# First pass's tables built inside the unit loop, rows loaded ahead of the experts, padding spread over more row loads, and result sends placed between the last scatters

## The edit

The spans of the first pass end one span earlier (EARLY 7 becomes 6). Its tables are made in units 25 to 28 of the loop, and a second set (`later_tables`, for the last 8 pairs of the first pass and the whole second pass) after the last span. SyncE loads the first 8 rows as soon as the first table is there. The part of the experts' set-up that VectorE does (`prepare`) and the bias rows move into the loop too; the bias is loaded as 8 rows and put in place by three DMAs, not by VectorE on 128 partitions. The 28 zero blocks are spread over 16 row loads. GpSimd's first 8 result sends stand between the 16 scatters of the last span, one behind every second. ScalarE's and VectorE's expert loops become two, since the total count is known later.

```diff
 ENTRIES = 2 * PAIRS
 MAX_TILES = TOKENS // SLOT + ENTRIES
+LATER = PAIRS + 8
 FIELD = 256
...
 ROW_UNITS, SENT_SETS = 12, 5
-EARLY = 7
+EARLY = 6
+FIRST_TILES = sum(SPAN_UNITS[:EARLY + 1]) * UNIT_TILES + PAIRS
+TABLES_AT, BIAS_AT, ROWS_AT = 25, 24, 27
 BASE_AT = {8 + 2 * e: e for e in range(E0)}
 ROUND_AT = {n: e for e, n in enumerate((9, 11, 13, 15, 19, 23, 27, 29))}
-BIAS_AT = 30
 PERMS = ((0, 1, 2, 3, 4, 5, 6, 7), (3, 0, 1, 2, 5, 6, 7, 4), (2, 3, 0, 1, 6, 7, 4, 5), (1, 2, 3, 0, 7, 4, 5, 6),
...
                 sp.sem_inc(rows_ready, 1)
 
             for k in range(RING):
                 i = j * RING + k
-                row = sp.value_load(env.row_table[0:1, bass.ds(i, 1)], min_val=0, max_val=(PAIRS + 1) * REGION - SLOT)
+                row = sp.value_load(env.row_table[0:1, bass.ds((i + base) % (2 * P), 1)], min_val=0, max_val=(PAIRS + 1) * REGION - SLOT)
                 sp.wait_ge(out_ready, i + 1)
                 sp.dma_start(rows[:, k, :], env.xg[bass.ds(row, SLOT), :]).then_inc(landed[k % (RING // 2)], 16)
                 if k > 0:
@@ -435,38 +436,36 @@
             announce(RING - 1)
 
         sp.wait_ge(tables, 1)
-        groups = count(sp, 1, ENTRIES // RING, ROW_TABLE // RING)
-        early = count(sp, 3, PAIRS // RING, MAX_TILES // RING)
+        early = count(sp, 1, PAIRS, FIRST_TILES) // RING
         early_rows(sp)
         group(0, [[]] * RING)
-        group(1, [[p for p in range(PAIRS) if p * RING // PAIRS == k] for k in range(RING)])
-        with sp.Fori(2, early) as j:
+        for j in range(1, 3):
+            group(j, [[p for p in range(PAIRS) if p * 2 * RING // PAIRS == (j - 1) * RING + k] for k in range(RING)])
+        with sp.Fori(3, early) as j:
             group(j, [[]] * RING)
         all_rows(sp)
+        sp.wait_ge(tables, 2)
+        groups = (count(sp, 0, ENTRIES, MAX_TILES) + RING + 1) // RING
         with sp.Fori(early, groups) as j:
-            group(j, [[]] * RING)
+            group(j, [[]] * RING, P - early * RING)
+
+    def send(pool, j, k):
+        wait_apart(pool, out_ready, j * OUTS + k + RING + 1, env.passed)
+        pool.indirect_dma_start(env.yt, bass.IndirectOffsetOnAxis(ap=token[:, k:k + 1], axis=0), result[:, k, :], None,
+                                bounds_check=TOKENS - 1, oob_is_err=False).then_inc(stored[k % LANDINGS], 16)
+        if k >= 2:
+            pool.wait_ge(stored[(k - 2) % LANDINGS], j * (16 * OUTS // LANDINGS) + 16 * ((k - 2) // LANDINGS + 1))
+            pool.sem_inc(result_free, 1)
+        elif not isinstance(j, int):
+            pool.wait_ge(stored[(k - 2) % LANDINGS], j * (16 * OUTS // LANDINGS))
+            pool.sem_inc(result_free, 1)
 
     def experts_gpsimd(pool):
-        pool.wait_ge(tables, 1)
-        pool.sem_inc(result_free, OUTS)
-
-        def send(j, k):
-            wait_apart(pool, out_ready, j * OUTS + k + RING + 1, env.passed)
-            pool.indirect_dma_start(env.yt, bass.IndirectOffsetOnAxis(ap=token[:, k:k + 1], axis=0), result[:, k, :], None,
-                                    bounds_check=TOKENS - 1, oob_is_err=False).then_inc(stored[k % LANDINGS], 16)
-            if k >= 2:
-                pool.wait_ge(stored[(k - 2) % LANDINGS], j * (16 * OUTS // LANDINGS) + 16 * ((k - 2) // LANDINGS + 1))
-                pool.sem_inc(result_free, 1)
-            elif not isinstance(j, int):
-                pool.wait_ge(stored[(k - 2) % LANDINGS], j * (16 * OUTS // LANDINGS))
-                pool.sem_inc(result_free, 1)
-
-        groups = count(pool, 2, ENTRIES // OUTS, MAX_TILES // OUTS + 1)
-        for k in range(OUTS):
-            send(0, k)
+        pool.wait_ge(tables, 2)
+        groups = (count(pool, 0, ENTRIES, MAX_TILES) + OUTS - 1) // OUTS
...
-                send(j, k)
+                send(pool, j, k)
         pool.sem_inc(result_free, OUTS)
         for k in range(LANDINGS):
             pool.wait_ge(stored[k], groups * (16 * OUTS // LANDINGS))
...
@@ -522,15 +521,18 @@
             down(i, 1, pair[1])
 
         pe.wait_ge(tables, 1)
-        pe.wait_ge(low_weights, 2 * E0)
         pe.wait_ge(ready, 3)
         pe.sem_inc(part_ready, 1)
         turn_rows(0)
+        turn_later(pe)
+        weights_ready(pe)
         for e in range(2):
             up(0, e, PAIR_LIST[0][e])
         turn_rows(1)
         for entry in range(ENTRIES):
             pair, following = PAIR_LIST[entry % PAIRS], PAIR_LIST[min(entry + 1, ENTRIES - 1) % PAIRS]
+            if entry == PAIRS:
+                pe.wait_ge(tables, 2)
             if entry % 2 == 0:
                 word = pe.value_load(env.words[0:1, entry // 2:entry // 2 + 1], min_val=0, max_val=FIELD ** 3 - 1)
                 first, final = word % FIELD, word // FIELD % FIELD
...
+        dve.wait_ge(tables, 1)
+        early = count(dve, 1, PAIRS, FIRST_TILES)
+        with dve.Fori(0, early) as i:
+            tile(i)
+        dve.wait_ge(tables, 2)
+        total = count(dve, 0, ENTRIES, MAX_TILES)
+        with dve.Fori(early, total) as i:
+            tile(i)
         for k in range(OUTS - 1):
             i = total + k
             dve.wait_ge(result_free, i + 1)
             dve.tensor_scalar(token[:, bass.ds(i % OUTS, 1)], env.lane, 0.0, float(TOKENS), ALU.mult, ALU.add).then_inc(out_ready, 1)
 
...
-        experts = experts0(nc, env, ctx, tables, low, early_rows, all_rows, pad)
+        def weights_ready(pe):
+            pe.wait_ge(low, 2 * E0)
+            pe.wait_ge(w_loaded, 16 * (E0 + 5))
+
+        def turn_later(pe):
+            pe.wait_ge(counted, 3)
+            pe.transpose(turned[1][0:1, HALF:HALF + P], table[:, 1:2], env.idf[:, :]).then_inc(counted, 1)
+
+        def take_later(dve):
+            dve.wait_ge(counted, 4)
+            dve.tensor_scalar(env.row_table[:, P:2 * P], turned[1][0:1, HALF:HALF + P], float(SLOT), None, ALU.mult).then_inc(tables, 1)
+
+        experts = experts0(nc, env, ctx, tables, weights_ready, early_rows, all_rows, pad, turn_later, take_later)
...
                 sp.wait_ge(w_loaded, 16 * (e + 1))
                 sp.dma_start(raw[:, e, :], a["w_moe0"][e, :, :]).then_inc(w_loaded, 16)
-            sp.wait_ge(sum_ready, rest0 // HALF + 2)
+            sp.wait_ge(sum_ready, rest0 // HALF + 1)
             sp.wait_ge(w_loaded, 16 * (E0 + 1))
-            sp.dma_start(b2, a["b2"].broadcast_to([P, E0 * C])).then_inc(w_loaded, 16)
+            sp.dma_start(b2, a["b2"].rearrange("o (e c) -> (o e) c", e=E0)).then_inc(w_loaded, 16)
+            sp.wait_ge(based, E0 + 1)
+            for k in range(3):
+                sp.wait_ge(w_loaded, 16 * (E0 + 2 + k))
+                sp.dma_start(biasrow[32 * k:32 * k + 1, :, :], parts[k]).then_inc(w_loaded, 16)
             experts.sync(sp)
 
...
                         ranks(c, part)
+                if n == TABLES_AT + 2:
+                    pe.wait_ge(counted, 1)
+                    pe.transpose(spare[0:1, 0:P], table[:, 0:1], env.idf[:, :]).then_inc(counted, 1)
             ranks(SPANS - 1, 0)
             ranks(SPANS - 1, 1)
-            pe.wait_ge(counted, 1)
-            for k in range(2):
-                mm = pe.transpose(turned[0][0:1, k * P:(k + 1) * P], table[:, k:k + 1], env.idf[:, :])
-            mm.then_inc(counted, 1)
+            pe.wait_ge(summed, SPANS + 1)
             experts.tensor(pe)
...
-
-            def bias_rows():
                 link(dve.tensor_tensor(rest, rest, parts[1], ALU.subtract))
                 link(dve.tensor_copy(parts[2], rest))
-                biasrow = W[:, :].rearrange("p (e n) -> p e n", n=WCOLS)[:, :, 4 * H0:4 * H0 + C].bitcast(BF16)
-                link(dve.memset(biasrow, 0.0))
-                for k in range(3):
-                    link(dve.tensor_copy(biasrow[32 * k:32 * k + 1, :, :],
-                                         parts[k][32 * k:32 * k + 1, :].rearrange("p (e n) -> p e n", e=E0)))
+
+            def counts_to_words(words, cums, tiles, out):
+                two = lambda x: x[0:1, :].rearrange("p (a b) -> p a b", b=2)
+                link(dve.scalar_tensor_tensor(words, two(cums)[:, :, 0], float(FIELD + 1), two(tiles)[:, :, 0], ALU.mult, ALU.subtract))
+                link(dve.scalar_tensor_tensor(words, two(cums)[:, :, 1], float(FIELD ** 2), words, ALU.mult, ALU.add))
+                link(dve.tensor_scalar(out, words, -float(FIELD ** 2 + FIELD), None, ALU.add))
+
+            def first_tables():
+                dve.wait_ge(summed, EARLY + 2)
+                link(dve.tensor_scalar(whole1, seen_early[:, :], float(SLOT), None, ALU.max))
+                link(dve.tensor_scalar(whole1, whole1, SLOT.bit_length() - 1, None, ALU.arith_shift_right))
+                link(dve.tensor_copy(tiles1, whole1))
+                dve.scalar_tensor_tensor(full[:, :], seen_early[:, :], float(SLOT), tiles1, ALU.is_ge, ALU.mult)
+                dve.memset(from0[:, 0:1], 0.0)
+                link(dve.tensor_tensor_scan(cum1, tiles1, env.eps[:, 2:3].broadcast_to([P, PAIRS]), 0.0, ALU.add, ALU.add))
```

(150 more changed lines are left out.)

## The computation

```python
# t: 16 images x 32 x 32 pixels as 16384 tokens, C = 128; _ln_t is a layer norm without parameters
def _L0_ffn_ref(x, W_router, W1, b1, W2, b2):          # x = _ln_t(t), E = 8 experts, hidden 512
    logits = x_flat @ W_router
    probs = jax.nn.softmax(logits, axis=-1)
    topk_p, topk_i = jax.lax.top_k(probs, 2)
    topk_p = topk_p / topk_p.sum(axis=-1, keepdims=True)
    combine = (jax.nn.one_hot(topk_i, E) * topk_p[..., None]).sum(axis=1)
    out = jnp.zeros_like(x_flat)
    for e in range(E):
        h = jax.nn.relu(x_flat @ W1[e] + b1[e])
        y = h @ W2[e] + b2[e]
        out = out + combine[:, e:e + 1] * y
    return out.reshape(B, T, C)

x = x + _L0_conv_ref(_ln_c(x), ...)
t = t + _L0_ffn_ref(_ln_t(t), ...)                     # the layer that the change touches
x = x + _L1_conv_ref(_ln_c(x), ...)
t = t + _L1_ffn_ref(_ln_t(t), ...)
```

## Where the time went without the edit

| what | value |
|---|---|
| time, median of 3 runs | 1335.77 us (1333.09 to 1337.9) |
| the profiled execution: time, span | 1334.05 us, 1332.2 us |
| mean granted clock of TensorE | 0.916 |
| PE / DVE / ACT / POOL busy | 1099.8 / 911.0 / 781.0 / 554.4 us |
| TensorE busy by slices of 33.3 us | `6869796885515899999999999937999999974698` |
| GpSimd busy by slices | `0000015655573233333333333343899999993000` |
| granted clock by slices, tenths | `9979998998756999999999999969999999985599` |

### Profiler output for the unedited kernel

The page is one execution under the profiler, slowest core; times in us unless marked ns, Lnnn a source line. Parts: engine busy times, 40 slices in busy tenths (PEclk is TensorE's granted clock), DMA queues, the critical chain, the costliest instruction groups (busy, mean ns, idle before and its releaser), DMA issues. The chain is left out here.

```text
span 1332.2 us, 35015 instructions
## 1 busy us (share of the span) xinstructions
PE 1099.8 (83%) x9969; PEld 738.4 (55%) x9970; DVE 911.0 (68%) x2134; ACT 781.0 (59%) x2043; POOL 554.4 (42%) x406
## 2 busy tenths in 40 slices
PE   6869796885515899999999999937999999974698
PEld 2324344443305899999999989923434444422454
DVE  3653355774563677778777777723999999993677
ACT  5855476975703566666666666626556665632375
POOL 0000015655573233333333333343899999993000
PEclk9979998998756999999999999969999999985599
DMA  6200013231112221111111111121112222102000
GB/s 199 64 1 0 2 39 103 87 99 37 36 47 56 76 54 45 45 45 46 46 44 39 37 36 40 40 66 34 32 32 63 63 63 63 48 32 81 0 1 33
DMA packets 60827, 65.76 MB, mean 49 GB/s; under 512 B 9985, under 2 KB 50573, under 8 KB 60608
## 3 DMA queue, kind: packets, MB, share of 16 engines
q1 hardware_dynamic: 51776, 47.47, 12.3%
q0 software_dynamic: 8960, 17.00, 3.9%
HBM read 37.12 MB, written 28.88 MB: 50 GB/s over the span
## 5 line engine op out<-in xcount | busy, mean ns | idle before, releaser
L555 ACT ACTIVATE Y<-ps 128x256 f16<-128x256 f32 x584 | 217.1, 384 | 137.4 <-PE ps L512 82.5
L592 DVE SCALAR_TENSOR_TENSOR Y<-ps,Y 128x256 f16<-128x256 f32 x584 | 243.2, 422 | 76.5 <-ACT Y L555 63.2
L455 POOL DMA_INDIRECT expert_out<-Y x152 | 149.5, 983 | 328.1 <-DVE Y L611 311.1
L492 PE MATMUL ps<-Y,weights 128*128 128x128 f16 x1168 | 214.7, 221 | 8.0 <-DVE Y L592 6.6
L493 PE MATMUL ps<-Y,weights 128*128 128x128 f16 x1168 | 214.1, 221 | 0.0
L496 PE MATMUL ps<-Y,weights 128*128 128x128 f16 x1168 | 214.0, 221 | 0.0
L510 PE MATMUL ps<-weights,Y 128*128 128x128 f16 x1160 | 210.7, 220 | 2.8
L1048 POOL DMA_INDIRECT dispatched<-d_rows,slot x128 | 130.4, 1019 | 192.2 <-DVE slot L940 107.8
L512 PE MATMUL ps<-weights,Y 128*128 128x128 f16 x1160 | 210.3, 220 | 0.0
L511 PE MATMUL ps<-weights,Y 128*128 128x128 f16 x1160 | 210.3, 220 | 0.0
L1154 POOL TENSOR_TENSOR iv_pool_sum<-iv_pool_sum,iv_pool_part 128x1024 f32<-128x1024 f32 x80 | 188.7, 2359 | 11.8 <-DVE iv_pool_part L1369 3.8
(11 more groups left out here) (311 smaller groups left out, 2314.3 us busy)
## 6 DMA issues: line engine op xcount, KB each, us to landing
Y<-dispatched SPq DMA_DIRECT2D x152, 65.5 KB
X<-x SPq DMA_DIRECT2D x16, 512.0 KB, 4.4
iv_got<-expert_out SPq DMA_DIRECT2D x16, 512.0 KB, 4.3
out<-X SPq DMA_DIRECT2D x16, 512.0 KB, 3.1
Y<-w_moe SPq DMA_DIRECT2D x8, 512.0 KB
expert_out<-Y POOLq DMA_INDIRECT x152
dispatched<-d_rows,slot POOLq DMA_INDIRECT x128
Y<-w_last SPq DMA_DIRECT2D x1, 2048.0 KB
```

What stands on the lines that cost most here:

```text
L455: pool.indirect_dma_start(env.yt, bass.IndirectOffsetOnAxis(ap=token[:, k:k + 1], axis=0), result[:, k, :], None, bounds_check=TOKENS - 1, ...
L492: pe.matmul(out, high, xh, start=True, stop=False)
L555: act.activation(hh[e][:, part_cols[h]], hidden[e][h], ACT.Relu).then_inc(hi_ready[e], 1)
L592: dve.scalar_tensor_tensor(hl[e][:, cols], hidden[e][h], 0.0, hh[e][:, cols], ALU.max, ALU.subtract).then_inc(h_split[e], 1)
```

## Timing with the edit

The edit cost 0.64% of the run time.

| | before | changed |
|---|---|---|
| median | 1331.68 us (31 runs) | 1340.53 us (31 runs) |
| ratio, 95% interval | | 1.0064 (1.005 to 1.0077): slower by 0.6%, clear of the noise |
| span of the profiled execution | 1332.2 us | 1341.5 us |

What follows compares the result with a forecast made beforehand. The prediction took the expert loop to be bound by TensorE. An earlier start (27 us) plus spread padding (4 us) minus added costs (3 us) made 28 us, so 1308 us, between 1299 and 1321.

Steps and rivals of the forecast that it cites:

- The tables and row loads leave the gap: Before the expert loop: tables and first row loads leave TensorE's 19.75 us idle path, so experts start near 386, not 413.
- an earlier start is a gain of 27 us: At the start of the expert loop: experts starting near 386 us instead of 413 counted as 27 us gained.
- the last scatters may end later at no cost: Last span's scatters, with result sends between them: they end later, but their rows are wanted only in the second pass.
- The spread padding gives 4 us: Two expert-loop stretches with the padding: 118 matmuls too few, or 6.9 us, of which 4 us were expected back.
- About 3 us for the rest: Table operations in the unit loop, second loops of ScalarE and VectorE, slower first tiles: a cost of about 3 us.
- The rival, that pairs with too few early rows add filler tiles: Pairs under 128 early rows run filler tiles; ten more take 31 us, giving 1339 us; chance of slower 0.03.

## Afterwards

### Why the prediction was wrong

I forecast 1308 us, 28 us faster; measured were 1340.53 us against 1331.68, a ratio of 1.0064, slower by 8.9 us.

The main cause: the experts start 27.6 us earlier and lose 27.9 us in their first 16 tiles, where GpSimd's back-to-back indirect DMAs (mostly the scatters of the last span) hold up the other engines. Small losses elsewhere then decide the sign.

- **The tables and row loads leave the gap, and the experts start near 386 us: the number is right, the way to it partly luck.** The first expert matmul, which turns tile 0's rows, runs at 385.6 us in place of 413.2. I had put the last slots at 380.6 us and 5 us of later tables behind them, ahead of that matmul. The slots came at 385.4 us, 4.8 us late, the later tables took 3.8 us, and TensorE turned the rows without waiting for them. It waited afterwards: the first matmul on weights runs at 390.97 us, in place of 413.98 before, 23 us earlier. The changed kernel's timeline:

```profile
385.19 0.17 DVE L987 SCALAR_TENSOR_TENSOR slot<-r_pid,r_rank 128x16 uint32<-128x16 f32 x1
...
385.57 0.37 PE L479 MATMUL ps<-Y 128*128 128x128 f16 x2 [3.46 <-issue]
...
388.90 0.22 DVE L1063 SCALAR_TENSOR_TENSOR Y<-Y 128x1 f32<-128x1 f32 x1
389.04 0.28 DVE L598 CAST Y<-ps 127x128 f16<-127x128 f32 x1
...
390.97 0.27 PE L491 MATMUL ps<-Y,weights 128*128 128x128 f16 x1
```

- **That an earlier start is a gain of 27 us: wrong, and this is the step that failed.** It took the experts to run at their usual pace from the start. They overlap with GpSimd's last scatters, and while GpSimd issues indirect DMAs back to back, TensorE, ScalarE and VectorE in their expert loops hardly start an instruction. Tiles 0 to 16 took 85.0 us in place of 57.1, which is the whole head start of 27.6 us. Not all of that is GpSimd's doing: in tile 0 TensorE also waits 4.82 us, until the later tables are there. That the bursts do stop the engines is shown three ways. Twelve added indirect DMAs in one burst, in the middle of the old kernel's loop and on no path of its data, held one tile for 21.0 us in place of 2.9 and made the kernel 1.88% slower. With the first result sends moved back behind the scatters, TensorE ran 6 matmuls in the last 20 us of these, waiting for ScalarE, which had stood 15 us itself, and had the full pace 11 us after their end. And it is not the traffic: with 64 bytes of each row in place of 524 the burst held the tile as long, 21.67 us. Nor is it that GpSimd is busy at all: in a later layer of the kernel before it adds tensors for 149 of 160 us while TensorE is busy for 145 (the columns are the stretch, its length, busy time and instructions of TensorE, its weight loads, VectorE, ScalarE and GpSimd, then the granted clock, the DMA share and GB/s):

```profile
1040.00:1200.00 160.00, 145.40 (x531) 59.98 (x530) 152.81 (x142) 87.08 (x160) 149.13 (x64) 0.98 0.15 49
```

- **That the last scatters may end later at no cost, since their rows are wanted only in the second pass: wrong.** Nobody waited for the rows, true; but the sends among them stretched the scatters to 448 us, and the runs of DMAs that this made fell on tiles: two of six DMAs took tiles 4 and 7 to 10.8 and 11.0 us, one of four took tile 10 to 8.2, in place of 2.9. With the sends behind them, one long stop, with tile 1 at 28.2 us, took the place of the short ones, and the ratio was 1.0036 in place of 1.0064.
- **The spread padding gives 4 us: plausible, but hidden and not shown by itself.** With the sends behind the scatters, tiles 2 to 16 took 43.8 us against 50.0 before, with all the padding in these tiles before and most of it there. That is 6.2 us; in the changed kernel the stops covered it. No run spreads the padding alone.
- **About 3 us for the rest: too little.** Tiles 16 to 146 took 409.7 us in place of 402.2. The split of the passes one span earlier, alone in the old kernel, gives 3.0 of these 7.5 us, no more than such stretches differ without it; the rest stays open. As the stops and the head start cancel, this remainder, with 1.5 us behind the loop, is by the account of the two traces what makes the result slower and not even.
- **The rival, that pairs with too few early rows add filler tiles: did not happen.** Both kernels turn the rows of 147 tiles.

The trace of the kernel before held two warnings. In the first, SyncE had the tables at 393.9 us and issued its first row load at 407.55, though all it waited for had long been done. One of its steps there, two semaphore waits on scatters that had landed, in that trace:

```profile
L706 SPq EVENT_SEMAPHORE  x2: 697/703/709, 399.2 to 400.6; - x2
```

The numbers behind the name are the shortest, median and longest time in ns: 0.7 us for a wait that is already met. SyncE's first two row loads are 6.3 us apart, the next ones, with the scatters out, 1.1 to 1.7 us. I read that 13.7 us gap as latency that moving the tables would hide. By its steps it was the starvation itself, seen on the one engine that had work under the scatters, and moving TensorE's work there put it under the same brake.

The second lies earlier, in the loop over the units. GpSimd scatters back to back from 341.9 to 363.4 us there, and TensorE stands for 9.38 us with nothing to wait for that the profile shows:

```profile
363.64 2.18 PE L758 MATMUL ps<-t_both,X 128*128 128x136 f32 x8 [9.38 <-issue]
```

But a burst does not stop an engine at once everywhere. From 369.0 to 409.4 us GpSimd scatters without a break, and VectorE goes on at its full pace for 18 us, until 387.2, before its first gap; then steps of 0.7 us appear there too:

```profile
370.00:380.00 10.00, 3.86 (x18) 2.21 (x17) 9.00 (x32) 0.22 (x1) 7.59 (x8) 0.50 0.16 54
380.00:390.00 10.00, 0.00 (x0) 0.00 (x0) 7.71 (x37) 0.00 (x0) 7.57 (x9) 0.50 0.17 55
390.00:400.00 10.00, 0.59 (x2) 0.09 (x2) 1.84 (x9) 0.00 (x0) 7.57 (x9) 0.50 0.16 52
400.00:410.00 10.00, 0.00 (x0) 0.00 (x0) 0.00 (x0) 0.00 (x0) 7.31 (x8) 0.50 0.18 55
```

VectorE starts 32 and 37 instructions in the first two stretches. That code is written out in full, while the expert tiles run in loops with branches, where the stop set in after 2 to 3 us. Whether that is the difference, no run tests.

How GpSimd's issue holds up the other engines is not settled. That they wait for instructions is read from the idle time without a releaser and the steps of 0.7 us, not measured at the source. The Trainium skill, Runtime: NRT & Kernel Launch, section Instruction fetch mechanics, says that each sequencer streams its instructions ahead by DMA in 16 KiB blocks; the profile's instruction queue agrees in size, with 65 packets and 1.06 MB in both kernels. It would fit if the bursts held up that path, and an engine that has instructions at hand would then run on for a while, as VectorE does above; but no run shows it. The Trainium skill, SBUF — State Buffer, section Who interferes with whom, says that DMA never contends with a compute engine. At SBUF's ports that may hold, which no run here measures; as a rule for planning overlap it fails here, where the measurement decides: 14 matmuls in 15 us beside a burst of GpSimd's DMAs.

### What to carry to other kernels

A free dependency is not a free overlap: before work is moved under a stretch of back-to-back indirect DMAs of GpSimd, look how fast any engine steps in that stretch now, the queue engines too, since steps of 0.7 us on one of them are the price that the moved work will pay. Give such DMAs a stretch in which nothing else is wanted, or keep them single; on this kernel one per 2.9 us tile cost nothing that can be seen, and runs of four cost 5 us each. That an engine runs well for the first microseconds of such a stretch proves nothing for the rest of it. And when a test adds work to a queue that is just keeping up, check in the trace that it really came out spread.

### What the runs showed of the hardware that I had not expected

- Indirect DMAs of GpSimd in a row, one each 1.27 us, bring TensorE in the expert loop from 348 matmuls in 20 us to 14 in 15 us, with VectorE and ScalarE likewise. There it sets in 2 to 3 us after the first of them; for VectorE in the code ahead of that loop it set in after 18 us.
- It does not hang on the bytes: with 64 bytes of a row (15 GB/s, DMA engines busy to 8%) it is the same as with 524 (58 GB/s, 18%).
- It outlasts the burst: with the sends behind the scatters and the last of these issued at 408.7 us, TensorE went on at 415.4 us, and at the half clock (granted 0.50) until about 420 us.
